# Splitting a recurrent layer's expert weights in the routing stage, and one bias product per step

### What does this kernel compute?

```python
S, B, I, O, H, E, K = (128, 32, 128, 128, 128, 8, 2)
def step(carry, xt):                                   # one expert
    h, c = carry
    gates = xt @ Wi + h @ Wh + b                       # (128 -> 4 * 128)
    i_, f_, g_, o_ = jnp.split(gates, 4, axis=-1)
    c = jax.nn.sigmoid(f_) * c + jax.nn.sigmoid(i_) * jnp.tanh(g_)
    h = jax.nn.sigmoid(o_) * jnp.tanh(c)
    return ((h, c), h @ Wo + bo)
...
logits = flat_x @ router_w + router_b
top_vals, top_idx = jax.lax.top_k(logits, K)
rw = jax.nn.softmax(top_vals, axis=1)
mask = (top_idx.T[:, None, :] == jnp.arange(E)[None, :, None]).astype(x.dtype)
expert_x = (mask[..., None] * flat_x[None, None]).reshape(K, E, S_, B_, I_)
out = run_ke(expert_x, Wi, Wh, b, Wo, bo).reshape(K, E, N, -1)
y = jnp.einsum('ken,nk,keno->no', mask, rw, out)
```

### Which lines change?

All eight experts' weights are loaded during norm2 into a buffer of their own. ScalarE makes the high parts in the routing stage, two experts at its start and six after the mask rows; VectorE makes all low parts at the end of its work in routing. The bias products of both choices become one: a second record of routing holds for each expert the sum of the weights of both choices, and is transposed into the rows of the bias product. The product of a step comes behind the output product of its last expert, and is added in one operation.

```diff
 class RecurrentGate:
-    def __init__(self, nc, d, routing):
+    def __init__(self, nc, d, routing, expert_weights):
+        self.wp, self.wo = expert_weights
+        self.raw = routing.sbuf("expert_weights", [P, EXPERTS, 2 * GD + D])
...
     def load(self, sp):
...
+        for e in range(EXPERTS):
+            for name, at, width in (("Wi", 0, GD), ("Wh", GD, GD), ("Wo", 2 * GD, D)):
+                sp.dma_start(self.raw[:, e, at:at + width], self.d[name][e * P:(e + 1) * P, :]).then_inc(self.experts_in[e], 16)
         sp.wait_ge(self.later_in, 32)
+
+    def expert_high(self, act, e):
+        act.wait_ge(self.experts_in[e], 48)
+        for at, scale in ((0, WI_SCALE), (GD, WH_SCALE)):
+            self.nc.scalar.activation(self.wp[:, e, HI, at:at + GD], self.raw[:, e, at:at + GD], ACT.Copy, scale=scale)
+        self.nc.scalar.activation(self.wo[:, e, HI, :], self.raw[:, e, 2 * GD:], ACT.Copy, scale=WO_SCALE).then_inc(self.experts_hi, 1)
+
+    def expert_low(self, dve, e):
+        dve.wait_ge(self.experts_hi, e + 1)
+        for at, scale in ((0, WI_SCALE), (GD, WH_SCALE)):
+            self.nc.vector.scalar_tensor_tensor(self.wp[:, e, LO, at:at + GD], self.raw[:, e, at:at + GD], scale,
+                                                self.wp[:, e, HI, at:at + GD], ALU.mult, ALU.subtract)
+        self.nc.vector.scalar_tensor_tensor(self.wo[:, e, LO, :], self.raw[:, e, 2 * GD:], WO_SCALE, self.wo[:, e, HI, :],
+                                            ALU.mult, ALU.subtract)
...
 def route_recurrent(...)
         def _(act):
             A.preload_act_table(ACT.Exp)
+            for n in range(2):
+                gate.expert_high(act, n)
             act.wait_ge(gap_ready, 1)
             A.activation(e[:, :], e[:, :], ACT.Exp).then_inc(exp_ready, 1)
-            act.wait_ge(bias_in, 32 * CHUNKS)
-            A.activation(bias_blocks[:, :, :], bias_rows[:, :, :], ACT.Copy, scale=OUT_SCALE)
             act.wait_ge(rows_psum, 1)
-            A.activation(rows16[:, :, :], psR[:, :, :], ACT.Copy).then_inc(rows16_ready, 1)
-            A.activation(rows[:, :, :], psR[:, :, :], ACT.Copy)
+            A.activation(rows16[:, :, :], psR[:, 0, :, :], ACT.Copy).then_inc(rows16_ready, 1)
+            for n in range(2, EXPERTS):
+                gate.expert_high(act, n)
+            act.wait_ge(rows_psum, 2)
+            A.activation(rows[:, :, :], psR[:, 1, :, :], ACT.Copy)
...
         def _(dve):
-            V.memset(bias_rows[:, :, :], 0.0).then_inc(cleared, 1)
-            own(V.memset(record[:, :, 2 * EXPERTS:], 0.0))
+            V.memset(bias_blocks[:, :], 0.0).then_inc(cleared, 1)
+            own(V.memset(record[:, 0, :, 2 * EXPERTS:], 0.0))
+            own(V.memset(record[:, 1, :, EXPERTS:], 0.0))
...
-            own(V.tensor_scalar(weights[:, 0, :], r1[:, :], 1.0 / OUT_SCALE, None, ALU.mult))
-            own.link(V.tensor_scalar(weights[:, 1, :], e[:, :], 1.0 / OUT_SCALE, None, ALU.mult))
-            own(V.tensor_tensor(logits[:, :, :], first[:, :, :], wide(weights[:, 0, :]), ALU.mult))
-            own.link(V.tensor_tensor(shares[:, :, :], second[:, :, :], wide(weights[:, 1, :]), ALU.mult))
-            V.tensor_tensor(shares[:, :, :], shares[:, :, :], logits[:, :, :], ALU.add)
+            own(V.tensor_tensor(first[:, :, :], first[:, :, :], wide(r1[:, :]), ALU.mult))
+            own.link(V.tensor_tensor(second[:, :, :], second[:, :, :], wide(e[:, :]), ALU.mult))
+            own.link(V.tensor_tensor(record[:, 1, :, 0:EXPERTS], first[:, :, :], second[:, :, :], ALU.add))
+            V.tensor_scalar(shares[:, :, :], record[:, 1, :, 0:EXPERTS], 1.0 / OUT_SCALE, None, ALU.mult).then_inc(record_ready, 1)
+            for n in range(EXPERTS):
+                gate.expert_low(dve, n)
...
 def recurrent_experts(...)
             def output_bias(s):
-                for k in range(2):
-                    o = bias_output(s, k)
-                    if o >= 2:
-                        pe.wait_ge(out_added, o - 1)
-                    T.matmul(psY[:, o % 2, :], rows[:, s, :], bias_blocks[:, k, :], start=True, stop=True).then_inc(out_psum, 1)
+                o = bias_output(s)
+                pe.wait_ge(out_added, o - 1)
+                T.matmul(psY[:, o % 2, :], rows[:, s, :], bias_blocks[:, :], start=True, stop=True).then_inc(out_psum, 1)
 
             def output_product(u):
...
+                if e == EXPERTS - 1:
+                    output_bias(step_of(u))
 
-            output_bias(0)
             for u in range(UNITS + 2):
                 if u < UNITS:
-                    if u < EXPERTS:
-                        pe.wait_ge(weights_ready, u + 1)
-                    else:
+                    if u >= EXPERTS:
                         pe.wait_ge(hidden_lo, u - EXPERTS + 1)
...
-                    if u >= EXPERTS and expert_of(u) == 1:
-                        output_bias(step_of(u))
...
             def add_output(o):
...
+                if o == bias_output(s):
+                    here = H[:, s * CHUNKS:(s + 1) * CHUNKS, :].rearrange("p c d -> p (c d)")
+                    V.tensor_tensor(here, psY[:, o % 2, :], here, ALU.add).then_inc(out_added, 1)
+                    return
```

More of the change, by code:

```diff
@@ L550 @@
 EXPERTS = 8
+GATES = 4
+GD = GATES * D
 NEVER = -3.0e38
@@ L594 @@
 class RecurrentGate:
-    def __init__(self, nc, d, routing):
+    def __init__(self, nc, d, routing, expert_weights):
         self.nc, self.d = nc, d
+        self.wp, self.wo = expert_weights
+        self.raw = routing.sbuf("expert_weights", [P, EXPERTS, 2 * GD + D])
+        self.experts_in = [routing.sem(f"experts_in{e}") for e in range(EXPERTS)]
+        self.experts_hi = routing.sem("experts_hi")
         self.logits = routing.psum("logits", [P, 512])
@@ L642, in logits_product, with route_recurrent @@
         pass
-def route_recurrent(nc, ident, d, weights, shares, mask_rows, rows, bias_blocks, gate):
+def route_recurrent(nc, ident, d, shares, mask_rows, rows, bias_blocks, gate):
     COLS = 32
@@ L656, in route_recurrent @@
         m1, m2, e, r1, work = (per_token[:, n, :] for n in range(5))
-        bias_rows = m.sbuf("bias_rows", [P, 2, CHUNKS * D])
-        record = m.sbuf("record", [P, TILES, COLS])
+        record = m.sbuf("record", [P, 2, TILES, COLS])
         rows16 = m.sbuf("rows16", [P, SEQS, P], F16)
-        psR = m.psum("psR", [P, SEQS, P])
+        psR = m.psum("psR", [P, 2, SEQS, P])
         (cleared, bias_in, own_sem, gap_ready, exp_ready, record_ready, rows_psum, rows16_ready, stored) = (
@@ L667, in _ @@
         def _(sp):
-            sp.wait_ge(cleared, 1)
-            for t in range(CHUNKS):
-                for k in range(2):
-                    here = COLS * t + EXPERTS * k
-                    sp.dma_start(bias_rows[here:here + EXPERTS, k, t * D:(t + 1) * D], d["bo"]).then_inc(bias_in, 16)
+            load_bias_blocks(sp, bias_blocks, d["bo"], cleared, bias_in)
             sp.wait_ge(rows16_ready, 1)
@@ L676, in _ @@
                              rows16[COLS * t:COLS * t + 2 * EXPERTS, :, :]).then_inc(stored, 16)
+            sp.wait_ge(bias_in, 16 * CHUNKS)
             sp.wait_ge(stored, 16 * CHUNKS)
@@ L682, in _ @@
             A.preload_act_table(ACT.Exp)
+            for n in range(2):
+                gate.expert_high(act, n)
             act.wait_ge(gap_ready, 1)
             A.activation(e[:, :], e[:, :], ACT.Exp).then_inc(exp_ready, 1)
-            act.wait_ge(bias_in, 32 * CHUNKS)
-            A.activation(bias_blocks[:, :, :], bias_rows[:, :, :], ACT.Copy, scale=OUT_SCALE)
             act.wait_ge(rows_psum, 1)
-            A.activation(rows16[:, :, :], psR[:, :, :], ACT.Copy).then_inc(rows16_ready, 1)
-            A.activation(rows[:, :, :], psR[:, :, :], ACT.Copy)
+            A.activation(rows16[:, :, :], psR[:, 0, :, :], ACT.Copy).then_inc(rows16_ready, 1)
[3 more added lines that the diff above has]
+            A.activation(rows[:, :, :], psR[:, 1, :, :], ACT.Copy)
         @block.tensor
         def _(pe):
[L693 to L696, removed]
+            for n in range(2):
+                pe.wait_ge(record_ready, n + 1)
+                for b in range(SEQS):
+                    last = nc.tensor.transpose(psR[:, n, b, :], record[:, n, b * CHUNKS:(b + 1) * CHUNKS, :].rearrange("p c j -> p (c j)"),
+                                               ident[:, :])
+                last.then_inc(rows_psum, 1)
         @block.vector
@@ L708, in _ @@
             V.tensor_tensor(e[:, :], m2[:, :], m1[:, :], ALU.subtract).then_inc(gap_ready, 1)
-            V.tensor_copy(record[:, :, 0:EXPERTS], first[:, :, :])
-            V.tensor_copy(record[:, :, EXPERTS:2 * EXPERTS], second[:, :, :]).then_inc(record_ready, 1)
+            V.tensor_copy(record[:, 0, :, 0:EXPERTS], first[:, :, :])
+            V.tensor_copy(record[:, 0, :, EXPERTS:2 * EXPERTS], second[:, :, :]).then_inc(record_ready, 1)
             dve.wait_ge(exp_ready, 1)
@@ L731, with recurrent_experts @@
 STEPS, WIDTH = SEQS, SEQ
```

(61 more changed lines are left out.)

### What did one profiled run look like?

How to read it: one execution, slowest core, us unless ns; L and a number is a source line. 1 busy time by engine, 2 the same in 40 slices (tenths; PEclk the granted TensorE clock), 3 DMA queues, 4 the chain that set the end, 5 groups by cost and what they waited for, 6 DMA issues and landing times. The chain is left out here.

```text
span 1740.8 us, 30280 instructions
## 1 busy us (share of the span) xinstructions
PE 1424.8 (82%) x10964; PEld 786.2 (45%) x10964; DVE 1337.2 (77%) x2230; ACT 1019.5 (59%) x1339; POOL 458.6 (26%) x375
## 2 busy tenths in 40 slices
PE   1486468999999999999993479888887987569998
PEld 0333223444444444444442125545544554437776
DVE  8876499888888888888887456776685772648888
ACT  2201475555655565556554248777776978437886
POOL 7253100000000000000001337777676779200000
PEclk9988589999999999999996669999998999559999
DMA  3000241010100110111100430233033110100000
GB/s 90 12 0 1 65 109 31 19 25 25 25 19 25 25 25 19 25 25 25 21 5 1 99 73 18 59 74 71 6 74 75 44 32 2 50 1 8 12 12 19
DMA packets 62930, 58.50 MB, mean 34 GB/s; under 512 B 8816, under 2 KB 58832, under 8 KB 62800
## 3 DMA queue, kind: packets, MB, share of 16 engines
q1 hardware_dynamic: 61776, 54.65, 13.2%
q0 software_dynamic: 1024, 2.10, 0.5%
HBM read 29.27 MB, written 2.23 MB: 18 GB/s over the span
## 5 line engine op out<-in xcount | busy, mean ns | idle before, releaser
L878 ACT ACTIVATE lstm_gates<-lstm_ps,lstm_bias 128x1024 f32<-128x1024 f32 x248 | 275.3, 1113 | 267.4 <-PE lstm_ps L821 264.0
L816 PE MATMUL lstm_ps<-lstm_masked_x,lstm_weight_parts 128*128 128x512 f16 x1488 | 366.9, 385 | 22.4 <-DVE lstm_output_weight_parts L913 21.1
L1312 POOL TENSOR_TENSOR att_prob_parts<-att_prob,att_prob_parts 128x512 f16<-128x512 f32 x256 | 305.1, 1197 | 168.3 <-ACT att_prob_parts L1297 166.0
L821 PE MATMUL lstm_ps<-lstm_hidden_parts,lstm_weight_parts 128*128 128x512 f16 x1344 | 326.6, 379 | 0.0
L1296 ACT ACTIVATE att_prob<-att_psS,att_prob_gain 128x512 f32<-128x512 f32 x256 | 182.6, 713 | 117.6 <-PE att_psS L1167 114.9
L497 POOL TENSOR_TENSOR norm_parts<-norm_norm,norm_parts 128x512 f16<-128x512 f32 x24 | 28.2, 1178 | 831.4 <-DVE norm_norm L482 816.1
L816 PEld LDWEIGHTS lstm_ps<-lstm_masked_x,lstm_weight_parts 128*128 128x128 f16 x1488 | 144.0, 99 | 193.9 <-DVE lstm_output_weight_parts L913 25.5
L821 PEld LDWEIGHTS lstm_ps<-lstm_hidden_parts,lstm_weight_parts 128*128 128x128 f16 x1344 | 131.5, 98 | 158.6 <-issue 0.2
L1358 DVE TENSOR_REDUCE att_max<-att_psM 128x1 f32<-128x512 f32 x256 | 162.8, 684 | 47.1 <-PE att_psM L1196 45.4
L1297 ACT ACTIVATE att_prob_parts<-att_psS,att_prob_gain 128x512 f16<-128x512 f32 x256 | 182.7, 714 | 0.0
L1237 PEld LDWEIGHTS att_psV<-att_v_ones,att_prob_parts 128*128 128x128 f16 x3072 | 129.9, 101 | 94.6 <-POOL att_prob_parts L1312 42.2
(11 more groups left out here) (264 smaller groups left out, 2191.5 us busy)
## 6 DMA issues: line engine op xcount, KB each, us to landing
lstm_mask<-mask_rows SPq DMA_DIRECT2D x128, 128.0 KB, 3.9
att_q_twice<-att_qk SPq DMA_DIRECT2D x32, 256.0 KB, 4.1
att_k_parts<-att_qk SPq DMA_DIRECT2D x32, 256.0 KB, 4.9
att_q_lo_shift<-att_qk SPq DMA_DIRECT2D x16, 256.0 KB, 4.8
att_k_hi_ones<-att_qk SPq DMA_DIRECT2D x16, 256.0 KB, 4.8
lstm_weights<-in_Wi SPq DMA_DIRECT2D x8, 256.0 KB
lstm_weights<-in_Wh SPq DMA_DIRECT2D x8, 256.0 KB
routing_w<-in_we SPq DMA_DIRECT2D x16, 128.0 KB, 2.5
```

Of the source, the lines that this page charges most:

```text
L816: last = T.matmul(ps[:, (n - 1) % BANKS, k, :], wp[:, e, a, g * D:(g + 1) * D], xm[:, u % 2, k, b, :], start=x == 0, stop=first and x == 2)
L821: last = T.matmul(ps[:, (n - 1) % BANKS, k, :], wp[:, e, a, GD + g * D:GD + (g + 1) * D], hp[:, e, k, b, :], start=False, stop=x == 2)
L878: A.activation(gates[:, g, :, :], ps[:, (n - 1) % BANKS, :, :], ACT.Tanh if g == CELL else ACT.Sigmoid, bias=bias[:, at:at + 1], scale=1.0 ...
L1312: nc.gpsimd.tensor_tensor(pp[:, n % 4, LO, :], prob[:, n % 4, :], pp[:, n % 4, HI, :], ALU.subtract).then_inc(p_lo, 1)
```

### How fast was the old version?

| | |
|---|---|
| Time, median of 3 runs | 1741.21 us (1740.33 to 1742.6) |
| The profiled execution, its time and its span | 1742.55 us, 1740.8 us |
| Mean granted clock of TensorE | 0.916 of full speed |
| Busy share of the span | TensorE 82%, VectorE 77%, ScalarE 59%, GpSimd 26% |
| Norm2, about 157 to 185 us | TensorE 10.21 us busy in 157 to 183, clock 0.56 |
| Routing, 185.4 to 201.1 us | VectorE's last work in it starts at 194.89 and takes 0.42 |
| First step, 206 to 280 us | TensorE 48.68 busy, clock 0.88; VectorE 66.13; ScalarE 50.46 |
| 280 to 368 us | TensorE 85.92 busy, clock 0.98; VectorE 77.82; ScalarE 49.12 |
| 368 to 456 us | TensorE 86.02 busy, clock 1.00; VectorE 78.48; ScalarE 51.01 |
| The five stretches of 88 us up to 808 us | TensorE 86.02 busy in each, clock 1.00 |

### Did it help?

Change in run time: -1.6%.

The kernel after takes 1714.24 us (median, 1712.57 to 1717.2), the kernel before 1741.9 us beside it: a ratio of 0.9844 with a 95% interval of 0.9829 to 0.9859. It is 27.7 us faster, where 13.6 us had been forecast, and 1714.24 lies under the range of 1723.5 to 1733.

The account below looks back on a forecast made before the run. VectorE was taken to pace the first step and TensorE, over 97% busy, to bound the later ones. The terms +1.7 - 7.6 - 6.3 - 2.1 + 0.7 = -13.6 us gave 1728 us, range 1723.5 to 1733.

Parts of the forecast that it names:

- the main term: Second step: TensorE's wait for VectorE's addition ahead of a bias product goes, counted once, 2.1 us.
- TensorE over 97% busy: Later steps of the recurrent experts: taken as bound by TensorE, over 97% busy.
- One product fewer per step: Later steps: one bias product goes from each of seven, 0.9 us each, 6.3 us off.
- VectorE's additions: Later steps: taken as bound by TensorE, so the sum has no term for cheaper additions by VectorE.
- The later start of the stage: Routing: eight low splits behind VectorE's last work, 11.2 us, make the next stage begin 6.7 us later.
- The start of the first product: Start of the recurrent stage: the first gate product comes 5.6 us after it, not 10.6, returning 5.0 us.
- The first step without splits: First step, paced by VectorE: six units shrink from 52.7 to 45.1 us without splits, 7.6 us off.
- The end: End of the recurrent stage: the last step's bias now comes last, 0.7 us more.
- The rival, a half clock through the first step: First step: TensorE's clock stays at half, 13 us over eight units; 1743 us with the wait kept; slower given 0.03.

Follow-up runs that it names:

- the bias part alone: The kernel before with only the bias products merged into one; loads and splits of the experts' weights stay in the first step: 1717.94 us, ratio 0.9866.
- the weights' part alone: The kernel before with only the loads moved to norm2 and the splits to routing; two bias products and eight additions a step stay: 1734.22 us, ratio 0.9959.

### Why was the prediction wrong?

The time was forecast at 1728 us (1723.5 to 1733), 13.6 us faster; it was 1714.24, 27.7 us faster. The direction was right, and so was the mechanism of the main term. The step that failed is the size of that term: the wait of TensorE at the boundary between two steps of the recurrent stage, put at 2.1 us, gave 16.8.

- **The main cause, mis-sized.** Most of the gain is that a wait of TensorE is gone at seven step boundaries: 16.8 of the 27.7 us. The kernel before made two bias products per step, and the second had to wait until VectorE had added the last expert's output and so emptied its bank. The prediction counted this wait once, 2.1 us. It came at each of seven boundaries, 14.0 us in the trace of before. Two kernels show that it is the cause. With the wait put back into the changed kernel, one product and one addition kept, it took 1744.4 us (1733.08 to 1754.06), no less than the 1740.89 before beside it, and eight units with one boundary took 92.21 us, as before, and not 89.15. The other kernel has the weights prepared in routing, two products and all eight additions, and only the order of the outputs differs, so that from the second step on no product waits for an addition: against the same kernel with the wait, the stretch from the ninth hidden state to the last fell from 635.07 to 618.29 us. That is 16.8 of the 23.15 us that the change brings there. More than the 14.0 us of waiting is in it. The first boundary gave 3.93 us (92.85 against 88.92): behind the wait TensorE's clock was down, at 0.65 of full speed over 4.5 us (0.62 in the kernel before), and at 1.00 without the wait. Each later boundary gave 2.15 us and not 2.0; where the other 0.15 comes from is not seen.
- **Why it was counted once.** The 2.1 us stood in a table cut at 320 us, which holds one boundary of the seven. The same row counted eight records, two to a product, so four of the sixteen bias products. Every later boundary was left to an average, "TensorE over 97% busy"; the 88.00 - 86.02 = 1.98 us that each such stretch was short of full were that wait.
- **One product fewer per step.** Forecast 0.9 us in each of seven steps, 6.3 us. Eight units with one product are 0.91 us shorter than with two and no wait (89.15 against 90.06). This was right.
- **VectorE's additions.** Left out of the sum, in steps that TensorE bounds. Rightly: the kernel with two products and no wait has all of them and loses only the 0.91 us per step of TensorE's.
- **The later start of the stage.** Forecast 6.7 us for eight low splits behind routing; it was 6.9 from the start of norm2. The splits ran for 11.3 us (194.07 to 205.40) where 11.2 were forecast. The new small operations took 0.2 us and not 0.6, and the next stage began 1.15 us behind VectorE and not 0.7, so two small misses cancel. The weights did land in time: no split waited for them.
- **The start of the first product.** Forecast 5.0 us back, since only the mask and the masked input were left ahead. It gave 3.2: the mask's transfers let VectorE begin 6.16 us after the stage began, where 6.25 were measured before. The forecast of 5.6 us to the first product left some 4.3 for the mask; no row stood behind that, and the row at hand showed 6.25. The first hidden state was another 1.0 us later against the first product, over a stretch in which TensorE's granted clock was 0.69 (214 to 222 us) against 0.81 in the stretch of before that answers to it (211.7 to 219.7).
- **The first step without splits.** Forecast 7.6 us from the first to the seventh hidden state, measured 7.95 (44.73 against 52.68).
- **The end.** The last bias product behind everything: forecast 0.7 us, measured 1.35. The granted clock was 0.50 there (900 to 905 us), and the product took 2.02 us where it takes 1.08 in the steps.
- **What the change doesn't touch.** The profile after is 1.5 us shorter ahead of norm2 and 1.0 behind the start of norm3. No cause is known, and it counts among the 27.5 us between the two spans.
- **The rival, a half clock through the first step.** It did not come: from 222 to 275 us the granted clock was 1.00.

The parts are nearly additive: the bias part alone took 1717.94 us (-23.0), the weights' part alone 1734.22 (-6.7), together 29.7 us against the 27.7 of both at once. The weights' part so gives less than the bias part, though it is the larger edit.

### What carries over to other kernels?

A wait that belongs to a repeated boundary has to be counted over the whole loop before it is priced: ask for an engine's waits over all steps, not over the window in which it was met. In a stage bound by TensorE, a small idle share ("97% busy") can hide more than the work that is taken away, so look at what each of these gaps waits for. With two banks in turn, put an extra output where the bank it takes was emptied a unit ago. The order of the outputs alone was worth 16.8 us here, and one bias product fewer per step 6.4.

### What did the runs show of the hardware?

TensorE's clock can fall at a wait of 2 to 3 us in the midst of dense work. The figures here are the granted clock over the 4.5 us from the end of each wait. In the kernel with the wait put back, whose waits were 2.94 us long once and 2.85 six times, it was 0.67, 0.66, 0.66 and 0.66 at the first, third, fourth and seventh boundary and 1.00 at the other three. Behind the seven waits of about 2.0 us of the kernel before it was 0.62 at the first and 1.00 at six, and with the weights' part alone 0.65 at the first and 1.00 at six. The first boundary is the one that follows the less busy first step. In the three kernels without the wait it was 1.00 around all seven places.

```profile
299.82:304.32 4.50, 4.50 (x11) 1.63 (x12) 3.69 (x10) 0.00 (x0) 0.00 (x0) 0.62 0.42 57
393.72:398.22 4.50, 4.50 (x19) 2.04 (x20) 4.34 (x10) 0.74 (x1) 0.00 (x0) 1.00 0.20 56
```

These are the 4.5 us behind the first and the second wait of the kernel before; of the last three figures of a line the first is the granted clock. A wait so costs its own time and, where the clock falls, another 1.5 to 1.8 us. The kernel with the longer waits is uneven: 21 us between the fastest and the slowest of its 10 runs, against 5.4 in 14 runs of the kernel before. Why the clock falls at some boundaries and not at others of the same length stays open.
